# Self attention from a directly turned x1, pair swaps as products and 32-row tiles, with products of zeros between the experts' first products

### What is the reference?

```python
def _layernorm(x): m, v = mean(x), var(x); return (x - m) / sqrt(v + 1e-5)
...
    def _L0_attn_ref(x, Wq, Wk, Wv, Wo, bo):      # 16 heads of 16, each batch 32 positions
...
            rot = jnp.stack([-x2, x1], axis=-1).reshape(t.shape)
            return t * cos + rot * sin
...
        q = _rope(q)
        k = _rope(k)
        i = jnp.arange(n)
        add_mask = jnp.where(i[:, None] >= i[None, :], 0.0, NEG).astype(x.dtype)
        scores = jnp.einsum('bhqd,bhkd->bhqk', q, k) * SCALE + add_mask
        attn = jax.nn.softmax(scores, axis=-1)
        out = jnp.einsum('bhqk,bhkd->bhqd', attn, v)
        out = out.transpose(0, 2, 1, 3).reshape(b, n, H * HD)
        return out @ Wo.T + bo

    def _L0_ffn_ref(x, gate_w, w1, w2):           # 8 experts, each takes its best 8 of a batch's 32 positions
...
        h = jax.nn.gelu(jnp.einsum('BElC,ECH->BElH', xin, w1), approximate=False)
        y = jnp.einsum('BElH,EHC->BElC', h, w2)
        y = y * top_p[..., None]
        out = jnp.zeros((B, T, C), x.dtype).at[b_idx, top_idx].add(y)
        return out
    x = x + _L0_xattn_ref(_layernorm(x, axis=-1), ctx_1024, ctx_1024, mask_Bx1x1xS2_if1, ...)
    x = x + _L0_attn_ref(_layernorm(x, axis=-1), ...)
    x = x + _L0_ffn_ref(_layernorm(x, axis=-1), ...)
    return x
```

### What was edited?

The row sums of Wo and of x are subtracted beforehand on VectorE, so that TensorE makes the turned and centred x1 directly (`wo_c`, `x_c`), and x1 itself as a third product; the statistics are read from PSUM. GpSimd writes copies of the key and query weights with neighbouring columns exchanged, and TensorE makes the swapped keys and queries as products (`ks`, `qs`) in place of the shuffles; VectorE works on both halves at once. The keys are written only once for each head of a pair, by ScalarE alone, and scores and attention run in tiles of 32 rows by 32 columns. Six single products of zeros (128x512, bf16) are put after the first products of experts 1 to 6. Most earlier products of zeros go, and rows of the second Wo are reordered on the way in.

```diff
-    a["causal"] = np.where((p[:, None] < S) & (p[:, None] < s[None]), NEG, 0.0)
+    a["causal"] = np.where(q[:, None] < s[None], NEG, 0.0)
...
-        rope_bank = {"k0": sbk[0], "k1": sbk[1], "q0": sbk[2], "q1": kv[0]}
+        side_bank = {"k": kvb[:, 0:D], "ks": kvb[:, D:2 * D], "q": obk[:, 0:D], "qs": tb[1][:, 0:D]}
         other_bank, xin_bank = kv, (sbk[:2], tb)
-        v2_bank, score, attended = tb[1], (kv[1], obk), sbk[:2]
+        v2_bank, inverse_bank = tb[1], sbk[:2]
         hid_bank = (kv[0], kv[1], sbk[2], obk)
-        proj2_bank = tb[0]
+        proj2_bank = sbk[2]
...
-            warm(tb[0], 3)
+            pe.wait_ge(*dve_x("x_c"))
+            for c in range(C):
+                mm(tb[c][:, 0:P], x_c[:, c * P:(c + 1) * P], ident, start=True, stop=False)
+            mm(sbk[2][:, 0:D], ident, x_b[:], start=True, stop=False)
             pe.wait_ge(d_late, 16)
+            pe.wait_ge(*dve_x("wo_c1"))
             for j in range(C):
                 pe.wait_ge(*dve_a(f"att{j}"))
-                m = mm(sbk[2][:, 0:D], att[:, j], wo[:, j], start=(j == 0), stop=(j == C - 1))
+                for c in range(C):
+                    m = mm(tb[c][:, 0:P], wo_c[:, j, c * P:(c + 1) * P], att[:, j], start=False, stop=(j == C - 1))
+                    if j == C - 1:
+                        m.then_inc(pe_e.sem, 1)
+                m = mm(sbk[2][:, 0:D], att[:, j], wo[:, j], start=False, stop=(j == C - 1))
             m.then_inc(pe_e.sem, 1)
...
             pe.wait_ge(*act_xT("x2"))
             pe.wait_ge(*dve_xT("x2"))
-            for n, c in kinds:
-                if (n, c) == ("q", 0):
+            for n, (w, side) in enumerate(((wks, "k"), (wqs, "q"))):
+                for z in range(2):
+                    if z:
+                        pe.wait_ge(*pool_w(f"exchanged{side}1"))
+                        w = exchanged[:, n]
+                    for c in range(C):
+                        m = product(side_bank[side + "s" * z][:, c * P:(c + 1) * P],
+                                    [(w[:, j, c * P:(c + 1) * P], xT2[:, j]) for j in range(C)])
+                    m.then_inc(pe_p.sem, 1)
+                if n == 0:
                     pe.wait_ge(*pool_i("ones"))
                     pe.wait_ge(*dve_n[1]("diagonal"))
                     mm(tb[0][:, 0:P], ones[:], diagonal[:], start=True, stop=True).then_inc(pe_p.sem, 1)
-                w = wks if n == "k" else wqs
-                product(rope_bank[name(n, c)][:, 0:P], [(w[:, j, c * P:(c + 1) * P], xT2[:, j]) for j in range(C)]
-                        ).then_inc(pe_p.sem, 1)
+            pe.wait_ge(d_cst, 16)
+            pe.wait_ge(*act_x("x1"))
+            for r in range(NQ):
+                rows32 = slice(Q * r, Q * (r + 1))
+                for b in range(B):
+                    mm(sbk[r][S * b:S * (b + 1), 0:4 * S], ident[rows32, rows32], over(k_("causal")[rows32], 4, 1), start=True, stop=False)
+            pe.wait_ge(*dve_p("sumq"))
+            pe.wait_ge(*act_p("kblk1"))
+            for f in range(2):
+                for c in range(C):
+                    for r in (2 * f, 2 * f + 1):
+                        rows32 = slice(Q * r, Q * (r + 1))
+                        for b in range(B):
+                            m = mm(sbk[r][S * b:S * (b + 1), c * 2 * S:(c + 1) * 2 * S], roped[rows32, 1, c, S * b:S * (b + 1)],
+                                   kblk[rows32, c, b].rearrange("p h k -> p (h k)"), start=False, stop=(c == C - 1))
+                m.then_inc(pe_ss.sem, 1)
             product(v2_bank[:, 0:D], [(xT2[:, j], wvs[:, j]) for j in range(C)]).then_inc(pe_p.sem, 1)
-            pe.wait_ge(*pool_w("causal8"))
-            for c in range(C):
-                for b in range(B):
-                    mm(score[c][S * b:S * (b + 1), 0:8 * S], ident[:, 0:S], causal8[:], start=True, stop=False)
             pe.wait_ge(*dve_d("sin"))
...
+            warm(tb[0], 3)
+            def self_attend(f):
+                pe.wait_ge(*dve_s(f"pT{f}"))
+                if f:
+                    pe.wait_ge(*act_s("att0"))
+                for h in range(2):
+                    for t in range(NQ):
+                        r, c = 2 * f + t // C, t % C
+                        dims = slice(c * P + Q * r, c * P + Q * (r + 1))
+                        for b in range(B):
+                            keys32 = slice(S * b, S * (b + 1))
+                            m = mm(rest[b][Q * t:Q * (t + 1), f * S:(f + 1) * S], vz[keys32, h, dims], pT2[keys32, f, 2 * t + h],
+                                   start=(h == 0), stop=(h == 1))
                 m.then_inc(pe_ss.sem, 1)
...
+            def inverse_sums(c):
+                pe.wait_ge(*act_s(f"rep{c}"))
+                mm(inverse_bank[c][:, 0:P], ri_rep[:, c].rearrange("p h d -> p (h d)"), ident, start=True, stop=True
+                   ).then_inc(pe_ss.sem, 1)
+            pe.wait_ge(*act_p("v1"))
+            self_attend(0)
+            pe.wait_ge(*dve_s("sub1"))
             pe.wait_ge(d_bo, 16)
             mm(proj2_bank[:, 0:D], ones[0:1], bo[:], start=True, stop=False)
-            pe.wait_ge(*act_p(f"v{B - 1}"))
-            self_attend(0)
             self_attend(1)
-            for c in range(C):
-                pe.wait_ge(*act_s(f"rep{c}"))
-                mm(score[c][:, 0:P], ri_rep[:, c].rearrange("p h d -> p (h d)"), ident, start=True, stop=True
-                   ).then_inc(pe_ss.sem, 1)
+            inverse_sums(0)
+            inverse_sums(1)
...
+                if 0 < e < E - 1:
+                    warm(sbk[0], 1)
...
...
+            act.wait_ge(*pe_e("x1T0"))
+            A(xT2[:, 0], tb[0][:, 0:P], ACT.Copy).then_inc(act_xT.sem, 1)
+            act.wait_ge(*dve_n[1]("stats"))
+            A(x1[:], sbk[2][:, 0:D], ACT.Copy).then_inc(act_x.sem, 1)
+            act.wait_ge(*dve_p("sumk"))
+            for h in range(2):
+                A(kblk[:, :, :, h], roped[:, 0].rearrange("p c (b k) -> p c b k", b=B), ACT.Copy, scale=k_("pairhead")[:, h:h + 1]
+                  ).then_inc(act_p.sem, 1)
             def self_exps(c):
                 act.wait_ge(*dve_s(f"sub{c}"))
                 A(ex[:, c], sc[:, c], ACT.Exp).then_inc(act_s.sem, 1)
-            key_blocks(0, range(4))
-            key_blocks(1, range(4))
+            def values_apart(h):
+                heads = "p (g t d) -> p g t d"
+                A(vz[:, h].rearrange(heads, t=2, d=DK)[:, :, h], v2_bank[:, 0:D].rearrange(heads, t=2, d=DK)[:, :, h], ACT.Copy,
+                  scale=rstd[:, 1:2]).then_inc(act_p.sem, 1)
+            self_exps(0)
             act.wait_ge(*pe_p("v"))
             act.wait_ge(*pool_i("vz"))
             act.wait_ge(*pool_n("rstd1"))
             values_apart(0)
             values_apart(1)
-            self_exps(0)
-            values_apart(2)
-            values_apart(3)
             self_exps(1)
...
+            def attended(f):
+                act.wait_ge(*pe_ss(f"a{f}"))
+                A(att_v[:, f], rest_all[:, :, f * S:(f + 1) * S], ACT.Copy).then_inc(act_s.sem, 1)
+            def inverses(f):
+                act.wait_ge(*dve_s(f"rinv{f}"))
+                A(ri_rep[:, f], over(ri2[:, 8 * f:8 * f + 8], DK, 2), ACT.Copy).then_inc(act_s.sem, 1)
+            attended(0)
+            inverses(0)
+            inverses(1)
+            attended(1)
...
-            pool.wait_ge(d_x, 16)
-            pool.wait_ge(d_rows, 16)
-            TT(x_b[:], x_sb[:], rows[:, 1], ALU.add).then_inc(pool_i.sem, 1)
-            pool.wait_ge(d_cst, 16)
-            pool.tensor_copy(causal8[:].rearrange("p (h k) -> p h k", h=8), over(k_("causal"), 8, 1)).then_inc(pool_w.sem, 1)
+            pool.wait_ge(d_late, 16)
+            for n, w in enumerate((wks, wqs)):
+                for z in range(2):
+                    pool.tensor_copy(exchanged[:, n].rearrange("p c (m t) -> p c m t", t=2)[:, :, :, z],
+                                     w.rearrange("p c (m t) -> p c m t", t=2)[:, :, :, 1 - z]).then_inc(pool_w.sem, 1)
             deviation(1)
-            for c in range(C):
-                pool.wait_ge(*dve_p(f"sumk{c}"))
-                TT(kblk[:, c].rearrange("p b (h k) -> p b h k", h=8)[:, :, 4:8],
-                   over(roped[:, 0, c].rearrange("p (b k) -> p b k", b=B), 4, 2),
-                   over(over(k_("headmask")[:, 4:8], S, 2), B, 1), ALU.mult).then_inc(pool_b.sem, 1)
...
+                if b == 0:
+                    dve.tensor_tensor_reduce(x_b[:], x_sb[:], rows[:, 1], 1.0, 0.0, ALU.add, ALU.add, accum_out=x_sum[:]
+                                             ).then_inc(dve_x.sem, 1)
+                    dve.wait_ge(*dve_x("x_b"))
+                    STT(x_c[:], over(x_sum[:, 0], D, 1), -1.0 / D, x_b[:], ALU.mult, ALU.add).then_inc(dve_x.sem, 1)
+                if b == 1:
+                    dve.wait_ge(d_late, 16)
+                    RED(wo_sum[:], wo, X, ALU.add).then_inc(dve_x.sem, 1)
+                if b == 2:
+                    dve.wait_ge(*dve_x("wo_sum"))
```

(109 more changed lines are left out.)

49 lines of the change are left out of this document (10 added, 39 removed).

### What does the profiler show before the change?

The page is one execution under the profiler, slowest core; times in us unless marked ns, Lnnn a source line. Parts: engine busy times, 40 slices in busy tenths (PEclk is TensorE's granted clock), DMA queues, the critical chain, the costliest instruction groups (busy, mean ns, idle before and its releaser), DMA issues.

```text
span 82.7 us, 2031 instructions; the slowest of 8 cores (79.2 to 82.7 us)
## 1 busy us (share of the span) xinstructions
PE 70.0 (85%) x820; PEld 45.9 (55%) x820; DVE 44.0 (53%) x149; ACT 30.8 (37%) x83; POOL 13.4 (16%) x25
## 2 busy tenths in 40 slices
PE   0026999988899999999899799997799999999960
PEld 0013787765697797875286235644666455555520
DVE  1221803569938549895759997764870343320050
ACT  0602234798763936820104946403056222000000
POOL 6370000746910000000034500003000000000000
PEclk9999999999999999999999999999999988888886
DMA  1979999999999999999999999999999300000001
GB/s 30 234 182 288 283 344 309 338 349 333 325 356 341 345 360 333 321 337 325 364 341 357 349 333 345 337 353 333 349 364 329 147 0 0 8 0 0 0 0 63
DMA packets 4194, 20.89 MB, mean 253 GB/s; under 512 B 469, under 2 KB 986, under 8 KB 2010
## 3 DMA queue, kind: packets, MB, share of 16 engines
q1 hardware_dynamic: 3754, 20.17, 73.1%
q10 hardware_dynamic: 432, 0.60, 2.5%
HBM read 20.64 MB, written 0.13 MB: 251 GB/s over the span
## 4 chain that ended last, share of the span: by engine, by line
PE 68%; DVE 16%; DMA 8%; issue 2%; ACT 1%; SPq 1%; DVEq 0%
PE kvb L360 11%; PE scores L629 10%; DMA wk<-in_wk 8%; PE scores L360 6%; PE scores L616 5%; PE tb L423 4%; PE obk L360 4%; PE scores L355 3%; PE obk L616 3%; PE scores L412 2%; PE kvb L616 2%; PE obk L439 2%; PE tb L360 2%; DVE rs L969 2%; DVE roped L973 2%
## 5 line engine op out<-in xcount | busy, mean ns | idle before, releaser
L677 ACT ACTIVATE probs<-scored,nmax 128x257 f32<-128x257 f32 x16 | 8.0, 502 | 2.5 <-DVE nmax L863 2.5
L629 PE MATMUL scores<-w,hidT 128*32 128x256 f32 x128 | 8.8, 437 | 0.0
L863 DVE CUSTOM_DVE_ANT_0 scored<-scores,mask_all 128x257 f32<-128x257 f32 x16 | 5.8, 419 | 1.9 <-PE scores L412 1.9
L629 PEld LDWEIGHTS scores<-w,hidT 128*32 128x32 f32 x128 | 4.6, 124 | 3.6
L790 POOL TENSOR_TENSOR ctxL<-ctxT,ctxH 128x516 fp32r<-128x516 f32 x3 | 3.9, 1307 | 11.0 <-ACT ctxH L664 11.0
L402 PE MATMUL tb<-cst,xn 128*128 128x128 f32 x2 | 0.7, 434 | 5.7 <-DVE xn L849 5.7
L423 PE MATMUL tb<-cst,probs 128*128 128x128 f32 x32 | 5.1, 280 | 0.4 <-ACT probs L677 0.4
L355 PE MATMUL scores<-zeros 128*128 128x512 bf16 x19 | 5.1, 380 | 0.1
L795 POOL TENSOR_TENSOR var<-mv,eps 128x1 f32<-128x1 f32 x3 | 0.6, 187 | 27.4 <-DVE mv L834 27.4
L870 DVE COPY pT<-tb 128x512 f32<-128x512 f32 x4 | 2.8, 692 | 3.1 <-PE tb L423 3.1
L616 PE MATMUL scores<-w,xin 128*32 128x256 f32 x64 | 4.2, 407 | 0.0
(11 more groups left out here) (209 smaller groups left out, 155.7 us busy)
## 6 DMA issues: line engine op xcount, KB each, us to landing
w<-in_w SPq DMA_DIRECT2D x16, 1024.0 KB, 20.8
late<-in_late SPq DMA_DIRECT2D x1, 1288.0 KB, 11.6
ctxT<-in_ctx SPq DMA_DIRECT2D x3, 258.0 KB, 8.6
ctxT<-in_ctx ACTq DMA_DIRECT2D x1, 258.0 KB, 3.0
wk<-in_wk SPq DMA_DIRECT2D x1, 256.0 KB, 6.3
wv<-in_wv ACTq DMA_DIRECT2D x1, 256.0 KB, 6.5
wq<-in_wq SPq DMA_DIRECT2D x1, 256.0 KB, 6.6
rows<-in_rows SPq DMA_DIRECT2D x1, 256.0 KB, 8.4
```

The costliest lines, as they stand in the source:

```text
L629: m = mm(y_bank[g][Q * j:Q * (j + 1), 0:D], hidT[e // 2][:, e % 2, k], w2[e][:, k], start=(k == 0), stop=(k == HC - 1))
L677: A(probs[:, h, r % 2, 0:KEYS], scored[:, i % RING], ACT.Exp, bias=nmax[:, i:i + 1], scale=-1.0, accum_out=rsum[:, b, r:r + 1]).then_inc(a ...
L863: dve.tensor_tensor_reduce(scored[:, i % RING], sbk[r][:, 0:KEYS], mask_all[:, b, 0:KEYS], -1.0, 3e38, ALU.add, ALU.min, accum_out=nmax[:, ...
```

### How long did it take before?

| what | value |
|---|---|
| time, median of 3 runs | 84.57 us (84.42 to 84.72) |
| the profiled execution's own time | 84.52 us |
| span of its slowest core (core 5) | 82.7 us |
| spans of all cores | 79.2 to 82.7 us |
| busy on core 5: TensorE, VectorE, ScalarE, GpSimd | 70.0, 44.0, 30.8, 13.4 us |
| granted clock on core 5, 61.4 to 65.0 us | 1.00 |
| granted clock on core 5, 67.6 to 79.0 us | 0.81 |
| granted clock on core 7, 61.4 to 79.0 us | 1.00 |
| data moved by DMA on core 5, 61.4 to 65.0 us, and 69.7 to 72.0 us | 325 GB/s, 7 GB/s |

### What happened to the run time?

The kernel now needs 8.7% more time.

The changed kernel took 92.24 us (median of 4 runs, 91.82 to 93.15) against 84.50 us (84.40 to 84.72), a ratio of 1.087 (95% interval 1.078 to 1.096). Two of the four runs of the changed kernel (92.32 and 93.15 us) were in the slower state that some executions take, and the ratio goes by the others. The profiled execution took 91.82 us, and its slowest core, core 5 again, spans 89.9 us against 82.7.

A forecast was written before the change was run, and what follows sets the result against it. It took one long chain from the attention's output to x2, with VectorE ending most waits, then TensorE alone in the experts, as the bound: 84.6 - 1.5 + 1.3 - 1.0, about 83.4 us, range 81.8 to 84.8 us.

The forecast's parts named there:

- The extra VectorE work in the cross attention costs about 0.3 us: Cross attention, first batch: the added VectorE operations were to cost about 0.3 us.
- Attention in 32x32 tiles needs twice the products, but a narrower tail gives that back: Self attention: twice as many products, offset by a narrower softmax tail without picking of halves; x2 some 1.8 us earlier.
- The rival that I named: Clock falls at the same place, zeros cost 1.4 us, issue-bound 32x32 tiles eat a microsecond: 85.0 us; slower had 0.19.
- The key products start 1.0 us earlier, the angles only 0.2 us: Self attention: direct turn starts key products about 1.0 us earlier; angles wait for x1's deviations, so some 0.2 us arrives.
- The first maximum comes 1.6 us earlier: Self attention: six 128x256 operations take 2.6 us, so the first maximum starts near 46.6 instead of 48.23 us.
- The sum for x2 starts 1.8 us earlier: End of the self attention: x2 was to start some 1.8 us before 54.37 us.
- Zeros cost 1.3 us and bring back about 1.0 us of clock: Experts: six products of zeros cost about 0.22 us each, 1.3 us in all; about half of 2.1 us clock loss returns.

### Why was the prediction wrong?

The prediction was 83.4 us, with 81.8 to 84.8; it came out at 92.24 us. It read most of the rewritten stretch well and missed two stops of TensorE that the rewrite caused, each followed by a fall of the clock to 0.50.

**The main cause** is these two stops. (1) In the first batch of the cross attention VectorE got two new operations, x plus bias and its centring. On core 5 they pushed a 128x64 product of VectorE to 0.13 us behind the start of a GpSimd subtraction, so it took 1.25 us instead of 0.22. TensorE idled 1.56 us, and its clock stood at 0.50 from 22 to 28 us. Core 3 of the same execution ran the same two operations, but there the product started 0.05 us ahead of the subtraction: it took 0.22 us, TensorE idled 0.33 us, and the clock stayed at 1.00. With both operations moved to later batches the stretch from the first masked scores to the attention's output took 22.79 us, as before the change (22.74), instead of 26.77, and the kernel was 2.96 us faster (88.97 against 91.93 us) than the changed kernel with only its last weight transfers held back, which on the same chip had both stops (2.3 us faster than the changed kernel with the mask in 4 products, timed once, which had both as well). (2) In the self attention, the tiles of 32x32 raised the number of matmul and weight load instructions that start within 5 us from at most 235 to 339. TensorE ran out of instructions for 1.9 to 3.2 us and then, on core 5, worked at 0.50 for 6 us. With the mask in 4 products instead of 16 the stop moved by exactly the 24 matmul instructions that were taken out ahead of it, and in every kernel that stopped, TensorE went on 1.2 to 1.6 us after a 16 KB packet of instructions had landed. With 176 matmul and weight load instructions fewer (half of the product with the values left out), and the first stop mended as well, both stops were gone, the clock was 1.000 on all cores, and the kernel took 82.92 us beside 83.82 us for the one before. With about 0.8 us for the products that it leaves out, it would be near 83.7 us (an estimate): without its stops the whole change comes to about the time of before.

Step by step:

- *The extra VectorE work in the cross attention costs about 0.3 us.* This step failed by far: the stretch grew by 4.03 us on core 5 and by 2.6 to 2.8 us on six other cores. On core 3, where nothing was pushed behind the subtraction, it grew by nothing at all, so the 0.3 us was wrong in both directions. I took the operations as lengths to be added. What mattered was their place against GpSimd's subtractions (1.0 us more on one product), and that the clock fell after the idle stretch behind them. The trace of before had the warning: a 128x128 product there takes 1.17 us beside the same subtractions (0.29 us without them), and the 128x64 product ahead of it starts only 0.06 us before the first of them, and I used such rows for the self attention only.
- *Attention in 32x32 tiles needs twice the products, but a narrower tail gives that back.* Right for the length of the products (64 matmul instructions of the first half took 0.74 us, the 32 before took 0.65), wrong for what it leaves out, the supply of instructions. The rival that I named, tiles bound by issue for another microsecond, had the right place but a wrong mechanism, and a size of 1 us where the stop alone took 2.93 on core 5 and the slower clock behind it more. That rival's own terms, 1.4 us for the zeros and a microsecond of the gain, also add up to 85.5 us, not to the 85.0 that I gave; both lie above the range.
- *The key products start 1.0 us earlier, the angles only 0.2 us.* Counted from the attention's output the key products start after 2.55 us instead of 3.47, which is 0.9 us less; the angles after 5.08 instead of 5.03 us, so that nothing of it arrives. They wait for the deviations of x1, as forecast.
- *The first maximum comes 1.6 us earlier.* It held. Counted from the attention's output it starts after 8.62 us instead of 10.17, which is 1.55 us less. Six operations of 128x256 in place of the small ones, and no GpSimd beside them, did what was expected.
- *The sum for x2 starts 1.8 us earlier.* Without the stops, and with half of the product with the values left out, that stretch (from the attention's output) took 14.06 us; with about 0.8 us for the products left out it would be 14.8 against 16.3 us: 1.5 us, of the size forecast. In the changed kernel it took 19.42 us.
- *Zeros cost 1.3 us and bring back about 1.0 us of clock.* The direction of both terms held, and both were too small. I had read 0.22 us each from six that took 1.47 us back to back. Each product of zeros costs 0.32 us on the chain, and the 16 instructions behind it take 1.00 us where half a group of 32 takes 0.87 to 0.93; all six cost about 2.5 us. They hold the clock fully at 1.00, which was worth 2.1 us in span between two cores of the kernel before. On core 5 this nets to +0.14 us, where I had +0.3. Added alone to the kernel before, the zeros made it 1.3% slower (84.89 against 83.82 us).

So the terms on the chain were about right or cancelled, and the 8.8 us between 83.4 and 92.24 us came from what no term held: where TensorE would stop, and at what clock it would go on. On core 5 that is 4.0 us in the cross attention, 4.6 us in the self attention (19.42 against the estimate of 14.8) and 0.9 us behind it, where the clock had not yet risen. Why a block of instructions comes so late is open. With the weight transfers held back the stop was as long as ever (2.4 to 3.3 us), but the queues were not yet empty when it began, so their part in the request is not settled. Nor is it settled how many instructions in how short a time make the stop; 285 within 5 us made none and 339 did, but in the kernel with 285 the count at which the others stop is reached only behind the self attention, where TensorE waits for VectorE anyway.

### What carries over to other kernels?

When small work is added to an engine ahead of the stretch that is changed, look for what it will land beside, not only for how long it is: in these rows an operation of VectorE with two inputs from SBUF that started 0.13 us behind a subtraction of GpSimd ended only with it (1.25 us), one that started 0.05 us ahead took 0.22 us, and so a shift of 0.2 us decided it. Count the instructions of TensorE in the densest few microseconds before cutting its products into smaller tiles: here fewer columns in each did not help, because the next block of instructions came late. A stop like those here (1.56 us and 2.93 us) is to be priced with the slow stretch behind it, and products of zeros between dense ones are to be priced at their full place on the chain (0.4 us each here), against the clock that they hold, which on one of the chips was there without them.

### What did the runs show of the hardware that was not expected?

- TensorE stops for want of instructions in straight-line code: 1.9 to 3.4 us over all cores and four kernels, always after the same 589 matmul and 589 weight load instructions, at 50 to 57 us, and it goes on 1.2 to 1.6 us after a 16 KB packet of instructions has landed.
- An idle stretch of TensorE of 1.56 us, after long work at 1.00, was followed by 0.50 for 6.8 us on one core and 3.4 us on six, although the engine was fully busy again; the core of the same execution with 0.33 us there kept 1.00.
- Six single products of zeros among the experts' first products kept the granted clock at 1.00 also through the 7 us of second products behind them, where nothing was inserted; without them it was 0.81 at 70 us on all eight cores of the same chip. On another chip the kernel before, without such zeros, kept 1.00 on all cores in six of seven runs.
